# Waits of the 32-to-64 product set block by block, and a tail with 64-token output tiles, later GpSimd products, a residual slot and two-level expert sums

## The edit

Five edits. The product of 32 to 64 channels waits for each block's own bank pair. The product with Wo is made as two 64-token tiles per quarter, not one of 128. GpSimd's products of the recurrence start once the denominator is there, and the factor r moves from GpSimd to VectorE, behind the reciprocal. In the expert stage the residual is copied by ScalarE to a slot of its own, which takes away one product with the identity; the bias product stands one tile later; ScalarE takes tiles 2, 4 and 6 instead of 3 and 6; GpSimd adds in two levels (4, then 2 experts) for seven tiles instead of one level for six; the last two sums of VectorE change places.

```diff
@@ -213,6 +213,7 @@
         bd_ps, bd_sb, v_in, sig_sb, scan_in = sem("bd_ps"), sem("bd_sb"), sem("v_in"), sem("sig_sb"), sem("scan_in")
         top_in, past_in, p_in, exp_sb, logits_in = sem("top_in"), sem("past_in"), sem("p_in"), sem("exp_sb"), sem("logits_in")
         centred, summed, prod_act = sem("centred"), sem("summed"), sem("prod_act")
+        den_in = sem("den_in")
         pool_y, x1_in, hx_in, out_ready = sem("pool_y"), sem("x1_in"), sem("hx_in"), sem("out_ready")

         block = ctx.enter_context(nc.Block())
@@ -410,9 +411,9 @@
         o_all, q_all, p_all = (x[:, 27 * TOK + (TOK + 8) * i:27 * TOK + (TOK + 8) * i + TOK + 1] for i in range(3))
         hid_hi, hid_lo, wd_hi, wd_lo = (parts[:, i:i + n] for i, n in ((0, 2048), (2048, 2048), (4096, 1024), (5120, 1024)))

-        PROD, POOL_SUMS = (E + 1) * CT, TILES - 2
-
-        ACT_PRODUCTS = (3, 6)
+        PROD, POOL_SUMS = (E + 2) * CT, TILES - 1
+
+        ACT_PRODUCTS = (2, 4, 6)
         prod = [Z[:, PROD * k:PROD * k + PROD] for k in range(TILES)]
         prod_all = Z[:, 0:PROD * TILES]
         stats = [Z[:, PROD * TILES + 64 * i:PROD * TILES + 64 * i + 64] for i in range(9)]
@@ -439,6 +440,10 @@

             acts = len([m for m in ACT_PRODUCTS if m <= n])
             return (prod_act, acts) if n in ACT_PRODUCTS else (prod_sb, n + 1 - acts)
+
+        def slot(e):
+
+            return prod_all.rearrange("p (k e c) -> p k e c", k=TILES, c=CT)[:, :, e]

         def gated_tile(n):

@@ -483,7 +488,10 @@
             keep_warm(WARM[2])
             pe.wait_ge(y_in, 1)
             for h in range(4):
-                mm(part(bank(5), h), by_row(past_p)[:, h], cut["wo"], start=True, stop=True).then_inc(wo_ps, 1)
+                for t in range(2):
+                    q = slice(64 * t, 64 * t + 64)
+                    ins = mm(part(bank(5), h)[q], by_row(past_p)[:, h, q], cut["wo"], start=True, stop=True)
+                ins.then_inc(wo_ps, 1)
             keep_warm(WARM[3])
             turn(1, dev)
             keep_warm(WARM[4])
@@ -529,9 +537,9 @@

                     pe.wait_ge(gates_in, 1)
                     nc.tensor.transpose(bank(0)[0:64, 0:128], gate, cut["ident"]).then_inc(gT_ps, 1)
-                    mm(bank(1), cut["ident"], dev, start=True, stop=False)
+                if n == 2:
                     pe.wait_ge(gT_sb, 1)
-                    mm(bank(1), gT[0:64, :], cut["bd"][0:64, :], start=False, stop=True).then_inc(bd_ps, 1)
+                    mm(bank(1), gT[0:64, :], cut["bd"][0:64, :], start=True, stop=True).then_inc(bd_ps, 1)

         def tail_scalar(act):
             tables = [0]
@@ -583,21 +591,22 @@
                 act.wait_ge(w1_ps, n + 1)
                 nc.scalar.activation(hid[:, TOK * f:TOK * f + TOK], bank(HID_RING[f]), ACT.Gelu,
                                      bias=cut["b1m"][:, f % 2:f % 2 + 1]).then_inc(hid_sb, 1)
+            nc.scalar.activation(slot(1), dev.rearrange("p (k c) -> p k c", c=CT), ACT.Identity).then_inc(bd_sb, 1)
             table(ACT.Exp)
             act.wait_ge(logits_in, 1)
             nc.scalar.activation(exps, lg, ACT.Exp).then_inc(exp_sb, 1)
             table(ACT.Sqrt)
-            act.wait_ge(bd_ps, 1)
-            nc.scalar.activation(prod_all.rearrange("p (k e c) -> p k e c", k=TILES, c=CT)[:, :, 0],
-                                 bank(1).rearrange("p (k c) -> p k c", c=CT), ACT.Identity).then_inc(bd_sb, 1)
             for n in ACT_PRODUCTS:
                 k = gated_tile(n)
                 act.wait_ge(ex_ps, n + 1)
                 act.wait_ge(gates_in, 1)
                 for e in range(E):
-                    ins = nc.scalar.mul(prod[k][:, CT * (e + 1):CT * (e + 2)], bank(EX_RING[n % 3])[:, CT * e:CT * e + CT],
+                    ins = nc.scalar.mul(prod[k][:, CT * (e + 2):CT * (e + 3)], bank(EX_RING[n % 3])[:, CT * e:CT * e + CT],
                                         gate[:, E * k + e:E * k + e + 1])
                 ins.then_inc(prod_act, 1)
+                if n == ACT_PRODUCTS[0]:
+                    act.wait_ge(bd_ps, 1)
+                    nc.scalar.activation(slot(0), bank(1).rearrange("p (k c) -> p k c", c=CT), ACT.Identity).then_inc(bd_sb, 1)
             norm(3)

         def tail_gpsimd(pool):
@@ -611,25 +620,25 @@
                 nc.gpsimd.tensor_tensor(r(wd_lo[:, w]), cut["wd"][:, w], wd_hi[:, w], ALU.subtract).then_inc(wd_split, 1)
             pool.wait_ge(top_in, 1)
             nc.gpsimd.tensor_tensor(past_e, o_all[:, 0:TOK], top_now, ALU.subtract).then_inc(past_in, 1)
+            pool.wait_ge(den_in, 1)
             pool.wait_ge(v_in, 1)
-            pool.wait_ge(exp_sb, 3)
+            pool.wait_ge(exp_sb, 4)
             nc.gpsimd.tensor_tensor(now_v, now_e, v_sb, ALU.mult).then_inc(pool_y, 1)
-            pool.wait_ge(exp_sb, 4)
             pool.wait_ge(p_in, 1)
             nc.gpsimd.tensor_tensor(past_p, past_e, p_all[:, 0:TOK], ALU.mult).then_inc(pool_y, 1)
             pool.wait_ge(pool_y, 2)
             nc.gpsimd.tensor_tensor(past_p, past_p, now_v, ALU.add).then_inc(pool_y, 1)
-            pool.wait_ge(pool_y, 3)
-            pool.wait_ge(sig_sb, 1)
-            nc.gpsimd.tensor_tensor(past_p, past_p, r_sb, ALU.mult).then_inc(pool_y, 1)
             pool.wait_ge(x1_in, 1)
             nc.gpsimd.tensor_tensor(hx, ht, x1, ALU.add).then_inc(hx_in, 1)

             for n in range(POOL_SUMS):
                 k = gated_tile(n)
                 pool.wait_ge(*products(n))
-                lower, upper = (prod[k][:, c:c + E // 2 * CT] for c in (CT, CT + E // 2 * CT))
-                nc.gpsimd.tensor_tensor(lower, lower, upper, ALU.add).then_inc(summed, 1)
+                for i, m in enumerate((E // 2, E // 4)):
+                    if i:
+                        pool.wait_ge(summed, 2 * n + 1)
+                    lower, upper = (prod[k][:, c:c + m * CT] for c in (2 * CT, (2 + m) * CT))
+                    nc.gpsimd.tensor_tensor(lower, lower, upper, ALU.add).then_inc(summed, 1)

         def tail_vector(dve):
             steps, norms = [0], [0]
@@ -711,9 +720,12 @@
             nc.vector.memset(starts(p_all[:, 0:TOK]), 0.0).then_inc(p_in, 1)
             dve.wait_ge(exp_sb, 4)
             step(tt(den, past_e, q_all[:, 0:TOK], ALU.mult))
-            step(tt(den, den, now_e, ALU.add))
+            tt(den, den, now_e, ALU.add).then_inc(den_in, 1)
+            dve.wait_ge(den_in, 1)
             step(nc.vector.reciprocal(den, den))
-            dve.wait_ge(pool_y, 4)
+            dve.wait_ge(sig_sb, 1)
+            step(tt(den, den, r_sb, ALU.mult))
+            dve.wait_ge(pool_y, 3)
             tt(past_p, past_p, den, ALU.mult).then_inc(y_in, 1)
             dve.wait_ge(wo_ps, 4)
             tt(x1, ht, bank(5), ALU.add).then_inc(x1_in, 1)
@@ -763,19 +775,19 @@
             def product(n):
                 k = gated_tile(n)
                 dve.wait_ge(ex_ps, n + 1)
-                tt(prod[k][:, CT:PROD].rearrange("p (e c) -> p e c", e=E), bank(EX_RING[n % 3]).rearrange("p (e c) -> p e c", e=E),
+                tt(prod[k][:, 2 * CT:PROD].rearrange("p (e c) -> p e c", e=E), bank(EX_RING[n % 3]).rearrange("p (e c) -> p e c", e=E),
                    gate[:, E * k:E * k + E].rearrange("p (e o) -> p e o", o=1).to_broadcast([128, E, CT]),
                    ALU.mult).then_inc(prod_sb, 1)

             def expert_sum(n):

                 k = gated_tile(n)
-                dve.wait_ge(bd_sb, 1)
+                dve.wait_ge(bd_sb, 2)
                 if n < POOL_SUMS:
-                    dve.wait_ge(summed, n + 1)
+                    dve.wait_ge(summed, 2 * n + 2)
                 else:
                     dve.wait_ge(*products(n))
-                m = 1 + (E // 2 if n < POOL_SUMS else E)
+                m = 2 + (E // 4 if n < POOL_SUMS else E)
                 step(reduce(tile(moe, k), prod[k][:, 0:CT * m].rearrange("p (e c) -> p c e", e=m), AX.X, ALU.add))
                 step(moments(moe, k))
                 return aggregate(k)
@@ -784,12 +796,14 @@
             dve.wait_ge(gT_ps, 1)
             nc.vector.tensor_copy(gT[0:64, :], bank(0)[0:64, 0:128]).then_inc(gT_sb, 1)
             product(1)
-            for n in range(2, TILES):
+            for n in range(2, TILES - 1):
                 if n not in ACT_PRODUCTS:
                     product(n)
                 expert_sum(n - 2)
-            expert_sum(TILES - 2)
-            expert_sum(TILES - 1).then_inc(var_in, 1)
+            expert_sum(TILES - 3)
+            product(TILES - 1)
+            expert_sum(TILES - 1)
+            expert_sum(TILES - 2).then_inc(var_in, 1)
             normalise(moe, res, out_ready)

         @block.gpsimd
@@ -1129,9 +1143,9 @@
             for v in range(0, 2 * G, 2):

                 pe.wait_ge(x_ready, (126, 128)[min(v // 2, 1)])
-                if v:
-                    pe.wait_ge(g_sb, v - 1)
                 for crossed in range(2):
+                    if v + crossed >= 3:
```

(1 more changed line is left out.)

## The program it belongs to

```
x = gelu(x @ fc1_w + fc1_b)            # 32 -> 64 channels
h = (x @ fc2_w + fc2_b)[..., 0]        # 64 -> 1
...
y = (A * p + E * vt) / (A * q + E)     # wkv, per token and channel
x = x + sr * y @ Wo
...
H = gelu(xf @ W1 + b1);  probs = softmax(H @ Wg + bg);  assign = argmax(probs)
out = sum_e where(assign == e, probs[:, e] * (H @ Wd[e] + bd[e]), 0)
h = layernorm(h + out)
```

## The kernel as it stood

| | us |
|---|---|
| median of 3 runs (lowest to highest) | 453.42 (452.5 to 453.87) |
| the profiled execution, its own time | 455.65 |
| its span (slowest core, core 2) | 453.8 |
| spans of the eight cores | 444.7 to 453.8 |
| busy: PE, DVE, ACT, POOL | 415.0, 250.1, 199.4, 224.3 |
| the 32 Gelus of line 1210: busy, mean of one | 33.9, 1.11 |
| idle time of ACT before those Gelus | 4.2 |
| tail, from the end of line 1308 to the end of the span | about 71 |

### Profiler output for the unedited kernel

The page is one execution under the profiler, slowest core; times in us unless marked ns, Lnnn a source line. Parts: engine busy times, 40 slices in busy tenths (PEclk is TensorE's granted clock), DMA queues, the critical chain, the costliest instruction groups (busy, mean ns, idle before and its releaser), DMA issues.

```text
span 453.8 us, 20280 instructions; the slowest of 8 cores (444.7 to 453.8 us)
## 1 busy us (share of the span) xinstructions
PE 415.0 (91%) x9435; PEld 299.1 (66%) x9435; DVE 250.1 (55%) x439; ACT 199.4 (44%) x296; POOL 224.3 (49%) x163
## 2 busy tenths in 40 slices
PE   7998999999999999998999999977997888999891
PEld 3674888999558889983788899545882111445461
DVE  3555586637467737474578437463540002774677
ACT  1630545751024478110345860012458887616531
POOL 3891798884819897673598975000040000240030
PEclk9998999999999999999999999998999999999997
DMA  8725000030240001204200010252000000000000
GB/s 160 193 71 168 8 5 5 10 90 3 74 132 6 4 10 31 63 4 132 78 4 4 9 34 3 51 166 105 5 4 1 2 1 1 0 0 1 1 1 23
DMA packets 10500, 18.89 MB, mean 42 GB/s; under 512 B 4488, under 2 KB 6064, under 8 KB 10288
## 3 DMA queue, kind: packets, MB, share of 16 engines
q1 hardware_dynamic: 7984, 16.22, 12.1%
q10 hardware_dynamic: 2240, 1.34, 1.3%
q0 software_dynamic: 192, 0.03, 0.2%
HBM read 10.78 MB, written 0.26 MB: 24 GB/s over the span
## 4 chain that ended last, share of the span: by engine, by line
PE 70%; DVE 14%; ACT 5%; DMA 4%; issue 4%; SPq 3%; ACTq 0%; DVEq 0%
PE ps L1084 15%; PE ps L985 9%; PE ps L1003 9%; PE ps L1069 8%; PE ps L1054 8%; PE ps L1035 5%; ACT arena L1210 4%; DMA modes<-modes 4%; PE ps L1138 4%; SPq L387 3%; PE ps L1064 3%; DVE arena L1226 3%; PE ps L901 2%; PE ps L453 2%; PE ps L952 1%
## 5 line engine op out<-in xcount | busy, mean ns | idle before, releaser
L1203 ACT ACTIVATE arena<-ps,arena 128x1024 f32<-128x1024 f32 x64 | 71.2, 1116 | 125.6 <-PE ps L1084 125.6
L318 POOL TENSOR_TENSOR modes<-arena 128x512 f32<-128x512 f32 (+1 forms) x78 | 104.0, 1373 | 41.6 <-ACT arena L1203 41.4
L1293 DVE STREAM_TRANSPOSE arena<-ps 128x512 f32<-128x512 f32 x128 | 83.7, 695 | 69.4 <-PE ps L1054 58.3
L1084 PEld LDWEIGHTS ps<-arena 64*64 64x64 f32 x4096 | 86.0, 135 | 28.5 <-issue 17.1
L1084 PE MATMUL ps<-arena 64*64 64x64 f32 x4096 | 81.3, 221 | 6.4 <-issue 4.1
L1054 PE MATMUL ps<-modes,arena 40*64 40x320 f32 x512 | 58.3, 447 | 6.2 <-DMA modes<-modes 6.2
L1226 DVE STREAM_TRANSPOSE arena<-modes 128x1024 f32<-128x1024 f32 x42 | 49.0, 1210 | 24.0 <-PE ps L985 22.3
L1069 PE MATMUL ps<-arena 64*64 64x512 f32 x384 | 58.4, 601 | 0.0
L985 PE MATMUL ps<-arena 128*64 128x80 f32 x1536 | 55.3, 233 | 1.8 <-issue 1.0
L985 PEld LDWEIGHTS ps<-arena 128*64 128x64 f32 x1536 | 54.0, 138 | 2.9 <-DVE arena L1226 1.4
L1184 ACT ACTIVATE modes<-ps 128x320 f32<-128x320 f32 x96 | 45.9, 485 | 9.2 <-PE ps L985 3.4
(11 more groups left out here) (166 smaller groups left out, 482.7 us busy)
## 6 DMA issues: line engine op xcount, KB each, us to landing
modes<-modes SPq DMA_DIRECT2D x56, 100.0 KB
arena<-sw SPq DMA_DIRECT2D x7, 640.0 KB, 5.3
arena<-tail_w SPq DMA_DIRECT2D x1, 1804.5 KB, 10.3
arena<-sw SPq DMA_DIRECT2D x4, 320.0 KB, 4.0
modes<-modes ACTq DMA_DIRECT2D x8, 100.0 KB
arena<-x SPq DMA_DIRECT2D x16, 48.0 KB
modes<-sw SPq DMA_DIRECT2D x1, 640.0 KB, 9.3
arena<-x ACTq DMA_DIRECT2D x2, 192.0 KB, 6.0
```

The lines of the kernel that those rows point to most:

```text
L318: nc.gpsimd.tensor_tensor(fold_buffer(u, q).rearrange("p (h w) -> p h w", w=32)[:, rows], src[:, 0, rows], src[:, 1, rows], ALU.subtract i ...
L1084: m = mm(bank(OUT_PAIRS[n % 3] + i)[cols, 64 * h:64 * h + 64], z_row(n // 4, a ^ i, z0)[q], back_w[q, q], start=False, stop=h == 7)
L1203: nc.scalar.activation(dst, src, ACT.Gelu, bias=cb if l else cb_raw[:, 0:1]).then_inc(x_ready, 2)
L1293: nc.vector.transpose(z_place(half, jh, jl, oh), bank(z_banks(n)[jh])).then_inc(z_sb, 1)
```

## A guess before measuring

Two stages were taken as the bound: ScalarE and TensorE waiting for each other in the 32-to-64 product, and VectorE slowed by GpSimd in the recurrence. 5.0 + 0.9 + 0.5 + 1.0 = 7.4 us off 453.4 gave 446.0, range 443.8 to 449.0.

## Timing with the edit

Change in run time: -1.6%.

The changed kernel takes 446.89 us (median of 5 runs) against 453.87 us for the kernel before on the same chip; the ratio is 0.9835 with a 95% interval of 0.9808 to 0.9861, or 7.5 us off (6.3 to 8.7). One of the five runs of the changed kernel took 454.48 us with a granted clock of 0.95 on four of its cores and is not in the ratio, which is why the ratio says 7.5 us where the two medians differ by 7.0.

What follows compares the result with a forecast made beforehand.

Steps and rivals of the forecast that it cites:

- The four terms: Predicted savings: product stage 5.0 us, recurrence 0.9, product with Wo 0.5, expert stage 1.0; sum 7.4 us.
- Product stage, forecast 5.0 us: 32-to-64 product: waiting for each block's own banks saves 4.5 us, up to 1.5 more from overlap; 5.0 taken.
- ScalarE should run through: Product stage: a pair's first block is made while the Gelus run, saving 16 x 0.28 = 4.5 us.
- the 1.5 us that were hoped for: Product stage: two Gelus overlap by 0.10 us; if that holds across pairs, up to 1.5 us more.
- Recurrence, forecast 0.9 us: Recurrence: holding GpSimd back frees some 1.8 us ahead of the reciprocal, r costs 0.7 behind it; net 0.9.
- the 0.7 forecast: Recurrence: predicted cost in us of the multiplication by r on VectorE, behind the reciprocal.
- Product with Wo, forecast 0.5 us: Product with Wo, 2.13 us: two half tiles side by side should save 0.5 us.
- Expert stage, forecast 1.0 us: Expert stage, VectorE's path: six shorter sums, a product moved to ScalarE, last sums rearranged, some slack lost; 1.0 us taken.
- the first sum starts no earlier: Expert stage: VectorE's first sum gains no earlier start, since it waits for ScalarE's product of tile 2.
- The way to be slower: GpSimd's longer sums slow VectorE's expert stage (5 us against 2.4 saved) and ScalarE gains nothing: about 456 us, chance 0.02.
- Its other condition: Second condition for ending slower: ScalarE gains nothing in the product stage because TensorE is as full as it.

## Afterwards

### Why the prediction came out right, and where it missed

The kernel became 7.5 us faster (ratio 0.9835, interval 6.3 to 8.7 us; medians of five runs 453.87 and 446.89 us), against a forecast of 7.4 us off and 446.0 us. The main cause is the waits of the 32-to-64 product: with that edit alone the stage from the first of the 32 Gelus to the addition of fc2_b fell from 39.31 to 35.66 us on every core, and with all other edits but not that one it stayed at 39.32 us and the kernel took 451.59 us, against 455.42 for the kernel before measured beside it.

That the total came out within 0.1 us of the forecast is luck. The four terms, read from the stages, measured 3.65, 0.76, 0.91 and 1.29 us where 5.0, 0.9, 0.5 and 1.0 were forecast: 6.6 and not 7.4, with the largest too high by 1.35 us and two others too low by 0.7 together. The rest lies inside the interval, or in a loss of clock that the forecast did not have (below).

**Product stage, forecast 5.0 us, measured 3.65: mis-sized.** The mechanism was right: before, a Gelu, then the product of two blocks, then the next Gelu made a ring of 2.40 us that no amount of free time on TensorE could shorten. Leaving out half of the 64-to-1 product left that period at 2.40 us. The step that failed is that ScalarE should run through, and with it the 1.5 us that were hoped for from Gelus that overlap across pairs. They do overlap (four in 4.16 us), but ScalarE still stands 0.18 us once in four blocks, so four blocks take 4.33 us. Neither engine's work alone asks for that: without a wait TensorE goes from one pair of blocks to the next in 2.05 us, and eight Gelus in a row take 8.20 us, so either could do four blocks in about 4.1 us. An estimate from these rows: 16 x (2.40 - 2.05) = 5.6 us was the most that the stage could give, so 5.0 was not out of reach. Some 1.8 us of it (8 x 0.23, an estimate too) went to a wait that the finer edit left: once in four blocks TensorE waits 0.26 us between two blocks for a Gelu and, being full, cannot make that up, so ScalarE stands in its turn. With half of the 64-to-1 product left out TensorE still waited in the middle of each pair, but had the time for it: no gap was left between the Gelus, and the changed kernel's stage fell further, to 32.98 us.

**Recurrence, forecast 0.9 us, measured 0.76: nearly right.** Two of VectorE's products had taken 1.56 and 1.64 us beside GpSimd and take 0.69 us without it, 1.8 us less; the multiplication by r adds 1.04 us, more than the 0.7 forecast, since GpSimd's last product still runs beside it. With GpSimd's first product started early again the two took 1.56 and 1.65 us, and the stage from the addition of fc2_b to the last multiplication of the recurrence 22.58 us instead of 21.09 (21.85 in the kernel before). The Trainium skill, "SBUF — State Buffer", section "Who interferes with whom", says that a VectorE instruction with two inputs in SBUF contends with a GpSimd instruction that reads SBUF, and one with a single such input does not outside its two-port modes. The trace agrees: the reciprocal, with one input, took 3.35 us beside GpSimd both before and after.

**Product with Wo, forecast 0.5 us, measured 0.91: mis-sized, on the low side.** The product in 64-token tiles takes 1.22 us against 2.13. With the 128-token tiles put back alone, the stretch from the last multiplication of the recurrence to the addition of this product went from 2.01 to 2.92 us. How much of it is the weight load (1.94 us for the loads before, 1.02 after) and how much the two halves working side by side was not separated.

**Expert stage, forecast 1.0 us, measured 1.29.** VectorE's sums do set the end. That the first sum starts no earlier than before was nearly right (4.0 us behind the gates, against 4.5 before): VectorE stands 2.53 us for ScalarE's copy of the bias slot. The sums of four slots then take 0.61 us and below, where those of five took 0.73 and below. With one level of sums on GpSimd, and so six slots for VectorE, they took 0.78 to 0.85 us, and the stage from the gates to the last normalisation 16.40 us instead of 14.90: seven sums at about 0.2 us make up the 1.5 us. The second level on GpSimd is thus what pays here. With six slots the stage is even 0.2 us longer than the 16.19 us before the change.

**The way to be slower** was that GpSimd's longer sums would slow VectorE in the expert stage as in the recurrence. They did not: the sums read only one operand from SBUF and took 0.59 to 0.61 us beside GpSimd and 0.57 without it, and the products, which read the other operand from PSUM, stayed at 0.66 to 0.69. Its other condition was that TensorE is as full as ScalarE in the product stage. So it is (2.05 us of work for two blocks on either), but before the change neither was full, and the stage gained 3.65 us all the same.

**What the forecast did not have:** about 1.0 us more is gone on cores where the kernel before lost clock behind the product with Wo. There the granted clock fell to 0.72 between 406 and 412 us on the slowest core. The warm-up products, which TensorE runs ahead of the next turn (the transposes for the feed-forward), took 5.30 us and held that turn up; in the changed kernel they take 3.70, and the turn waits for VectorE and not for them. Timelines of the slowest core, first of the kernel before, then of the changed one:

```profile
406.87 5.30 PE L453 MATMUL ps<-arena 128*128 128x512 f32 x8
...
412.00 0.60 PE L459 MATMUL ps<-arena 128*128 128x128 f32 x4
```

```profile
398.65 3.70 PE L458 MATMUL ps<-arena 128*128 128x512 f32 x8
...
402.63 0.78 PE L464 MATMUL ps<-arena 128*128 128x128 f32 x4 [0.28 <-DVE arena L679]
```

The windows of the kernel before on that core (stretch, its length, busy time and instructions of PE, PEld, DVE, ACT and POOL, granted clock, DMA share, GB/s):

```profile
402.00:406.00 4.00, 2.95 (x10) 1.64 (x8) 2.81 (x2) 0.00 (x0) 1.20 (x1) 1.00 0.00 0
406.00:412.00 6.00, 6.00 (x14) 2.91 (x13) 4.01 (x21) 1.79 (x3) 1.26 (x1) 0.72 0.00 0
```

The levels of the clock are 1.2 and 2.4 GHz, so 0.72 on average means more than half of the stretch at the lower one. TensorE had been busy 2.95 of the 4 us ahead of it. Five of eight cores show this before the change and none after it. Over all traces, the old tail shows such a fall on 8 of 24 cores (5, 1 and 2 of eight in three executions), the changed tail as a whole on none of 24, and with a part of it undone it comes back on one or two of eight: with the 128-token tiles put back it came in the experts (stage 16.13 instead of 14.90 us), with GpSimd early behind the product with Wo (stretch of 5.11 instead of 3.86 us). That the 64-token tiles cure it is therefore not shown; nor is it shown that the changed kernel is free of it, as each trace is one execution. It stays open which edit makes it rarer, if one does.

### What to carry to other kernels

When two engines wait for each other once per round, first ask what the ring of waits holds and what stands outside it: here the period was the Gelu plus the product of two blocks, and a finer wait broke the ring for 3.65 us without taking away any work. Then cap the gain by the time that each engine needs when it does not wait, from the start of one round to the start of the next (here 2.05 of 2.40 us, or 5.6 us for the stage), and expect less where both engines come out equally full and a wait between them is left: here 3.65 us. In a tail of dependent steps, move GpSimd's work beside an instruction that it does not slow, such as the reciprocal, rather than beside products with two SBUF inputs.

### What the runs showed of the hardware

In the tail the granted clock of TensorE fell on some cores and not on others in the same execution of the same program, at different places, each time for about 1 us of lost time (0.85 to 1.25 us); the dips could be told only because every stage without one repeats to 0.1 us. Warm-up products, meant to hold the clock, were themselves the delay when it fell: eight of them took 5.30 us instead of 3.70 and held up the turn that stands behind them in TensorE's order.
